# Two of thirteen rank rounds ahead of layer 0's picks, layer 2's norm finished slot by slot, the result stored through two queues

## The chip, the cores and the metric

The kernel runs on one core of a Trainium2 chip. A core has TensorE (PE in the profile; its weight loads are PEld), VectorE (DVE), ScalarE (ACT), GpSimd (POOL), SyncE (SP) and 16 DMA engines. Direct DMAs are issued here from SP and ACT, indirect ones (gathers and scatters by index) from POOL. The metric is the device time of one execution in microseconds; less is better. What a run gives for each kernel is a median of several executions.

## What is computed

A graph network with four layers on 3125 nodes of 256 features and 53125 edges (`src`, `dst`, a type and a weight each). Before each layer the node features `x` are normalised and passed through a relu, and the layer's result is added to `x`:

```
h = relu(layernorm(x));  x = x + L0(h)
h = relu(layernorm(x));  x = x + L1(h)
h = relu(layernorm(x));  x = x + L2(h)
h = relu(layernorm(x));  x = x + L3(h)
```

L0 multiplies by one weight, looks up two rows per node (its `src` and `dst` node), takes a softmax over 4 heads and mixes the heads. L1 sums the rows of the neighbours of each node and multiplies twice. L2 computes query, key and value, `enh = h + 0.1 * query_emb` times three weights, and attention over the edges, with a norm of its own. L3 is a second attention with small networks per edge.

## The kernel before

Node features lie in SBUF as `x_nodes`, 125 partitions of 25 nodes of 256 features (NR = 125, NB = 25). Each engine runs a program of its own in each phase, and the engines wait for one another by semaphores; the order of work is written out by hand. A phase ends with a barrier of all engines.

The first phase, `front`, does three things that depend little on each other:

- It sorts the edges by source. POOL writes the sorted records with 416 indirect DMAs (`scatter_records`, L255), 128 of them before layer 0's lookups and 288 behind them.
- It computes layer 0. DVE and PE make tables, SP stores them, and POOL gathers 2 x 25 blocks of rows from them, the picks (L468 and L470). DVE waits for all the picks and then computes the softmax and the mix (L727 to L746), copies layer 1's turned weights out of PSUM (L751), and takes the next norm (L140 to L762). ACT gives it an Exp (L825) and a Sqrt (L827).
- It ranks the edges by destination, in 52 blocks of 8 columns, four blocks to a round, thirteen rounds (`rank`). For each block PE, ACT and DVE take turns. PE adds histograms in eight steps (L532), and ACT copies each step back for the next one (L845). DVE then takes the carry (L777 to L780), makes the flags of the block after the next (L697, L699), which PE needs to turn them, and picks the hits of the block before (L768, L771). Round 0 is written out, rounds 1 to 12 run in a hardware loop with addresses from registers. All of `rank` stands behind the node work in the programs of DVE and of ACT.

The DVE program of `front` in the order of time is thus: layer 0's tables, a count of the destinations, the tiles' buckets (L599), the wait for the picks, layer 0's softmax and mix, the norm, thirteen rank rounds, the places (L794 to L800). POOL's is: 128 scatters, 50 picks, 288 scatters.

Layer 2's first phase begins on DVE with the norm of all the nodes at once: `center` takes the moments and subtracts the mean over 125 x 6400 elements (L148), and L1248 takes the relu and divides. Then `feed_products` runs five groups of five nodes. In a group DVE fills five slots (L1262), PE turns each of them (L212), DVE copies the turned ones (L237), and PE multiplies each with three weights (L221) while DVE takes the products (L1259 to L1261).

```python
def feed_products(dve, fill, take, slots, ps_turned, turned_slots, ps_product, sems, nw=1):
    ...
            dve.wait_ge(turned, at(g, TG, j + 1))
            fill(g * TG + j, slots[:, j, :]).then_inc(filled, 1)
```

The last phase ends with five steps on DVE, each of which finishes five nodes of every partition (L2111, L2113). Behind each step SP stores these nodes, 125 x 1280 values, 625 KB (L2006).

Of the kernel before, what the change touches and what calls it, by code (L numbers as in the profile page):

```python
# [5 lines left out]
ALU = mybir.AluOpType  # L6
# [53 lines left out]
TG = 5  # L60
BLK = 8
# [94 lines left out]
def since(ps, j, count):  # L156

    banks = ps.shape[1]
    return banks if j >= banks else min(count - k + j for k in range(count) if k % banks == j)

# [167 lines left out]
def front(nc, t, c, rec_src, rec_dst):  # L328


    with Phase(nc, "front") as phase:
# [145 lines left out]
        def _(pe):  # L477
# [40 lines left out]
            def rank(i):  # L518
                for n in range(4):
                    for j in range(BLK):  # L520
# [29 lines left out]
                        if n or not isinstance(i, int):  # L550
                            wait_for(pe, same_ready, at(i, 8, 2 * (n - 1) + half + 1))
                            add_earlier(i, (n - 1) % 4, j)
# [5 lines left out]
            each_round(pe, NBLK // 4, rank)  # L558
# [5 lines left out]
        def _(dve):  # L564
# [159 lines left out]
            buckets_of_tiles(1)  # L724
            dve.wait_ge(picked_ready, 2 * NB * 16)
# [23 lines left out]
            dve.wait_ge(w1_loaded, 64)  # L749
            dve.wait_ge(w1_turned, 1)  # L750
            dve.tensor_copy(w[:].rearrange("p k i d -> p (k i) d"), ps_turned[:, 0:4, 0:D]).then_inc(w1_ready, 1)  # L751
# [14 lines left out]
            def pick_hits(i, n):  # L766
                dve.wait_ge(hits_added, at(i, 4 * BLK, (n + 1) * BLK))
                dve.tensor_tensor(hits[:], ps_hits[:, n % 2, 0:BLK * 2 * NKEY].rearrange("p (j k b) -> p j k b", j=BLK, k=2),  # L768
                                  of_part[:, n % 4].unsqueeze(2).to_broadcast([128, BLK, 2, NKEY]), ALU.mult).then_inc(hits_picked, 1)
                dve.wait_ge(hits_picked, at(i, 4, n + 1))  # L770
                dve.tensor_reduce(slot_of[:, bass.ds(i * 4 * BLK + n * BLK, BLK)], hits[:], AX.XY, ALU.add).then_inc(slots_ready, 1)  # L771

            def rank(i):
                for n in range(4):
                    m = (n + 1) % 2
                    dve.wait_ge(hist_added, at(i, 4 * BLK, (n + 1) * BLK))
                    dve.tensor_scalar(carry[:], ps_nodes, float(BASE), float(BASE), ALU.is_ge, ALU.mult).then_inc(edge_step, 1)  # L777
                    dve.wait_ge(edge_step, at(i, 4, n + 1))
                    dve.tensor_tensor(base[:, m, 0, :], ps_nodes, carry[:], ALU.subtract).then_inc(edge_ready, 1)
                    dve.tensor_tensor(base[:, m, BLK, :], base[:, 1 - m, BLK, :], carry[:], ALU.add).then_inc(edge_ready, 1)  # L780
                    wait_for(dve, slots_ready, at(i, 4, n - 1))
                    make_flags(i, n, 2).then_inc(flags_made, 1)
                    if n or not isinstance(i, int):
                        dve.wait_ge(slots_ready, at(i, 4, n - 1)) if (n > 1 or not isinstance(i, int)) else None
                        pick_hits(i, n - 1)
            make_flags(0, 0, 0).then_inc(flags_made, 1)
            make_flags(0, 1, 0).then_inc(flags_made, 1)
            dve.sem_inc(edge_ready, 2)
            each_round(dve, NBLK // 4, rank)
# [12 lines left out]
        def _(act):  # L802
# [38 lines left out]
            def rank(i):  # L841
                for n in range(4):
                    for j in range(1, BLK):
                        act.wait_ge(hist_added, at(i, 4 * BLK, n * BLK + j))
                        act.copy(base[:, n % 2, j, :], ps_nodes).then_inc(base_ready, 1)  # L845
                        if j == 1 and (n or not isinstance(i, int)):
# [242 lines left out]
def layer_2_scores(nc, t, c, b, rec_dst):  # L1089
# [3 lines left out]
    with Phase(nc, "l2a") as phase:  # L1093
# [28 lines left out]
        nodes_ready, k_stored, others_ready = sem("nodes_ready"), sem("k_stored"), sem("others_ready")  # L1122
# [835 lines left out]
def layer_3_pool(nc, t, c, b, out):  # L1958
# [3 lines left out]
    with Phase(nc, "l3c") as phase:  # L1962
# [16 lines left out]
        x_ready, out_stored = sem("x_ready"), sem("out_stored")  # L1979
# [12 lines left out]
        def _(sp):  # L1992
# [10 lines left out]
            for g in range(NB // TG):  # L2003
# [3 lines left out]
            sp.wait_ge(out_stored, 16 * (NB // TG))  # L2007
# [20 lines left out]
        def _(act):  # L2028
# [14 lines left out]
            each_round(act, NIT, body)  # L2043

# [93 lines left out]
```

## Time and profile before

| | us |
|---|---|
| median of 3 runs | 4041.77 |
| lowest, highest | 4041.28, 4042.05 |
| the profiled execution | 4046.08 |
| its span, first to last instruction | 4044.3 |

Over the span DVE is busy 76% of the time, PE 67%, POOL 61% and ACT 54%. No engine is busy all the time, and the kernel is a row of stages with different limits. Such a profile is read by stages: where in a stage does the engine that ends it wait, and for whom. In the rows below, times are microseconds from the span's start. A row of a timeline has the start, the duration, the engine and line, the operation, what it writes and reads, how many instructions are merged in it, and in brackets how long the engine sat idle before it and what ended that.

### The profile page before, as it was taken

How to read it: one execution, taken by the hardware profiler on the slowest of the kernel's cores; microseconds unless marked ns; L12 is line 12 of the kernel's file. 1: busy time of each engine (PE TensorE's matmuls, PEld its weight loads, DVE VectorE, ACT ScalarE, POOL GpSimd, SP SyncE). 2: the span in 40 equal slices, each digit the busy share in tenths (PEclk: the TensorE clock that was granted, in tenths of full speed). 3: DMA queues.
4: the chain of work that ended last, by engine and by line, in shares of the span. 5: the costliest groups of instructions: out<-in, count | busy, mean ns of one | idle time of the engine just before them, and what ended most of it. 6: DMA issues, size and time to landing. Idle time of an engine off the chain costs nothing. (4 is left out here: it accounts for less than half of the span.)

```text
span 4044.3 us, 79158 instructions
## 1 busy us (share of the span) xinstructions
PE 2723.1 (67%) x13203; PEld 1849.0 (46%) x13204; DVE 3068.5 (76%) x8772; ACT 2182.2 (54%) x10013; POOL 2457.1 (61%) x2379
## 2 busy tenths in 40 slices
PE   0311466658888766999995766768767777757663
PEld 0210244434444445777774444445545555544442
DVE  6886544457777776999998888754279999988886
ACT  2000344458888800666663666312169999966663
POOL 0787777557777763777773555300067777756663
PEclk9955555579999987999997999989889999989998
DMA  2111100033333413666673555311178888855554
GB/s 72 27 17 25 34 2 1 1 114 103 101 101 102 91 30 97 204 201 202 207 205 94 161 158 161 86 53 57 54 211 247 253 249 250 250 166 154 154 152 119
DMA packets 247586, 502.10 MB, mean 124 GB/s; under 512 B 64306, under 2 KB 149529, under 8 KB 246524
## 3 DMA queue, kind: packets, MB, share of 16 engines
q0 software_dynamic: 133424, 358.39, 31.4%
q1 hardware_dynamic: 113930, 139.89, 11.0%
q10 hardware_dynamic: 170, 3.20, 0.2%
q14 instruction: 49, 0.40, 0.0%
q8 instruction: 13, 0.21, 0.0%
HBM read 415.67 MB, written 85.55 MB: 124 GB/s over the span
## 5 line engine op out<-in xcount | busy, mean ns | idle before, releaser
L255 POOL DMA_INDIRECT rec_src<-front_src_sorted,front_src_place x416 | 467.9, 1125 | 209.7 <-issue 129.8
L1914 PE MATMUL l3b_ps<-l_hid_src,l3b_sel_turned 126*128 x1760 | 445.3, 396 | 147.2 <-DVE l3b_hid L1945 147.2
L1889 ACT ACTIVATE l3b_hid<-l3b_hid 128x129 f32<-128x129 f32 x1760 | 519.9, 297 | 44.7 <-DVE l3b_hid L1951 42.1
L190 POOL DMA_INDIRECT l_rows<-tab_h,edge_others x440 | 419.1, 952 | 199.7 <-issue 125.1
L1914 PEld LDWEIGHTS l3b_ps<-l_hid_src,l3b_sel_turned 126*128 126x128 f32 x1760 | 319.3, 191 | 236.0 <-issue 198.3
L1871 POOL DMA_INDIRECT l3b_rows<-tab_dst,edge_others x275 | 318.8, 1159 | 118.7 <-issue 69.2
L2055 PE MATMUL l3c_ps<-l3c_weighted,l3c_sel 128*125 128x260 f32 x880 | 259.4, 429 | 149.5 <-ACT l3c_weighted L2036 84.7
L1499 POOL DMA_INDIRECT l2c_rows<-tab_kv,dst_pieces x220 | 208.3, 947 | 209.4 <-DVE l2c_weighted L1554 63.2
L1526 PE MATMUL l2c_ps<-l2c_weighted,l2c_sel 128*125 128x260 f32 x880 | 253.1, 413 | 119.4 <-DVE l_v L285 90.8
L2024 POOL DMA_INDIRECT l3c_rows<-tab_both,l_feats_at x275 | 264.3, 961 | 113.0 <-issue 57.1
L1889 ACT ACTIVATION_READ_ACCUMULATOR l3b_hid<-l3b_hid (+1 forms) x1760 | 328.4, 187 | 0.0
L1200 ACT ACTIVATE l2a_keys<-l2a_keys 128x64 f32<-128x64 f32 x880 | 213.8, 244 | 182.2 <-DVE l2a_keys L1316 182.2
L2040 ACT ACTIVATE l3c_weighted<-l3c_rows,l_score 128x64 f32<-128x64 f32 x880 | 233.4, 336 | 134.1 <-DMA l3c_rows<-tab_both,l_feats_at 132.9
L1511 ACT ACTIVATE l2c_weighted<-l2c_rows,l_score 128x64 f32<-128x64 f32 x880 | 232.9, 336 | 123.7 <-DMA l2c_rows<-tab_kv,dst_pieces 119.0
L1179 POOL DMA_INDIRECT l2a_rows<-tab_kv,edge_others x220 | 209.2, 951 | 130.5 <-issue 62.5
L1951 DVE SCALAR_TENSOR_TENSOR l3b_hid<-l3b_hid,l3b_a 128x516 f32<-128x516 f32 x440 | 286.5, 696 | 0.0
L918 ACT ACTIVATE l_lane_pieces<-l_lane_flags,dst_pieces 128x128 f16<-128x128 f16 x660 | 215.9, 390 | 112.0 <-DVE l_lane_flags L1007 112.0
L2055 PEld LDWEIGHTS l3c_ps<-l3c_weighted,l3c_sel 128*125 128x125 f32 x880 | 159.1, 200 | 249.6 <-DVE l3c_acc L285 184.3
L964 PE MATMUL l_ps<-l_rows,l_sel 128*125 128x257 f32 x880 | 233.9, 389 | 36.4 <-DMA l_rows<-tab_h,edge_others 35.1
L1526 PEld LDWEIGHTS l2c_ps<-l2c_weighted,l2c_sel 128*125 128x125 f32 x880 | 150.6, 191 | 221.7 <-DVE l_v L285 156.3
L1234 PE MATMUL l2a_ps<-l2a_q,l2a_k 125*128 x880 | 251.6, 409 | 0.0
L1231 PE MATMUL l2a_ps<-l2a_rel_wide,l2a_k 64*128 64x256 f32 x880 | 250.9, 406 | 0.0
(378 smaller groups left out, 7735.8 us busy)
## 6 DMA issues: line engine op xcount, KB each, us to landing
v_edges<-l2a_rows SPq DMA_DIRECT2D x110, 256.0 KB
l2c_rows<-v_edges SPq DMA_DIRECT2D x110, 256.0 KB
feats_edges<-l3b_rows_both SPq DMA_DIRECT2D x55, 256.0 KB
l3c_rows<-feats_edges SPq DMA_DIRECT2D x55, 256.0 KB
tab_both<-l3a_both_out SPq DMA_DIRECT2D x5, 1889.6 KB
l_rows<-tab_h,edge_others POOLq DMA_INDIRECT x440
feats_edges<-l3b_rows_both SPq DMA_DIRECT2D x55, 128.0 KB
l3c_rows<-feats_edges SPq DMA_DIRECT2D x55, 128.0 KB
```

What stands on the lines that cost most here:

```text
L190: pool.indirect_dma_start(rows(k, j), None, table, bass.IndirectOffsetOnAxis(ap=index[:, tile:tile + 1], axis=0)).then_inc(got[k], 16)
L255: pool.indirect_dma_start(rec, bass.IndirectOffsetOnAxis(ap=place[:, k:k + 1], axis=0), records[:, k, :], None).then_inc(group_done[n % 2] ...
L964: last = pe.matmul(ps_sum[:, k % 2 * UT + j, 0:D + 1], sel[:, k, j, 0:NR], rows[:, k, j, :], start=True, stop=True)
L1231: pe.matmul(ps[:, 4 + k % 2, j * D:(j + 1) * D], sel_turned[0:REL, k, j, 128:256], rel_wide[:].rearrange("r h d -> r (h d)"), start=True, ...
L1234: last = pe.matmul(ps[:, 2 + k % 2, j * D:(j + 1) * D], sel_turned[0:NR, k, j, 0:128], q[:, bass.ds(buckets[k * UT + j], 1), :].rearrange( ...
L1526: last = pe.matmul(ps[0:NR, k * UT + j, 0:D + H], sel[:, k, j, 0:NR], weighted[:, k, j, :], start=True, stop=True)
L1871: pool.indirect_dma_start(row_of(k, j), None, b["tab_both"] if (k, j) in BOTH else b["tab_dst"], bass.IndirectOffsetOnAxis(ap=c["other"][: ...
L1889: last = act.activation(units, units, ACT.Copy, accum_out=score[:, bass.ds((i * RING + k) * UT + j, 1), hd])
L1914: last = pe.matmul(ps[:, 2 + 2 * j + half, 0:HA // 2], sel_turned[0:NR + 1, k, j, :], hid_src[:, bass.ds(buckets[k * UT + j], 1), half * ( ...
L1951: dve.scalar_tensor_tensor(hid[:, k, j, :], hid[:, k, j, :], 0.0, a2[:], ALU.max, ALU.mult).then_inc(weighted, 1)
L2024: pool.indirect_dma_start(rows[:, k, j, :], None, b["tab_both"].rearrange("n (k w) -> (n k) w", w=FW), bass.IndirectOffsetOnAxis(ap=b["fea ...
L2055: last = pe.matmul(ps[0:NR, k * UT + j, 0:D + H], sel[:, k, j, 0:NR], weighted[:, k, j, :], start=True, stop=True)
```

## The change

It has three parts.

1. In `front`, two rounds of `rank` (RANK_EARLY = 2, eight blocks) are written out ahead of the wait for the picks, on PE, DVE and ACT; the loop runs rounds 2 to 12. On DVE the copy of layer 1's turned weights moves ahead of them too. On ACT the Exp and the Sqrt stand behind the early rounds.
2. In layer 2, `center` no longer writes `h`, and the pass behind it goes away. The fill of each slot computes `(x - mean) / std` for one node, waits for that, and writes `relu(h) + bias` into the slot. The relu of `h` itself is taken where the product is taken.
3. The result's groups 0, 2 and 4 are stored by SP, groups 1 and 3 by ACT.

```diff
+RANK_EARLY = 2
...
-            each_round(pe, NBLK // 4, rank)
+            for i in range(RANK_EARLY):
+                rank(i)
+            with pe.Fori(RANK_EARLY, NBLK // 4) as i:
+                rank(i)
...
             buckets_of_tiles(1)
...
+            dve.wait_ge(w1_loaded, 64)
+            dve.wait_ge(w1_turned, 1)
+            dve.tensor_copy(w[:].rearrange("p k i d -> p (k i) d"), ps_turned[:, 0:4, 0:D]).then_inc(w1_ready, 1)
+            make_flags(0, 0, 0).then_inc(flags_made, 1)
+            make_flags(0, 1, 0).then_inc(flags_made, 1)
+            dve.sem_inc(edge_ready, 2)
+            for i in range(RANK_EARLY):
+                rank(i)
             dve.wait_ge(picked_ready, 2 * NB * 16)
...
-            dve.wait_ge(w1_loaded, 64)
-            dve.wait_ge(w1_turned, 1)
-            dve.tensor_copy(w[:].rearrange("p k i d -> p (k i) d"), ps_turned[:, 0:4, 0:D]).then_inc(w1_ready, 1)
             center(step, c["x"][:], None, moments, stats, var_ready)
...
-            make_flags(0, 0, 0).then_inc(flags_made, 1)
-            make_flags(0, 1, 0).then_inc(flags_made, 1)
-            dve.sem_inc(edge_ready, 2)
-            each_round(dve, NBLK // 4, rank)
+            with dve.Fori(RANK_EARLY, NBLK // 4) as i:
+                rank(i)
...
-            act.wait_ge(logits_ready, 1)
-            act.activation(alpha[:, 1], alpha[:, 0], ACT.Exp).then_inc(exps_ready, 1)
-            act.wait_ge(var_ready, 1)
-            act.activation(stats[:, 2, :], stats[:, 1, :], ACT.Sqrt).then_inc(std_1_ready, 1)
...
-            each_round(act, NBLK // 4, rank)
+            for i in range(RANK_EARLY):
+                rank(i)
+            act.wait_ge(logits_ready, 1)
+            act.activation(alpha[:, 1], alpha[:, 0], ACT.Exp).then_inc(exps_ready, 1)
+            act.wait_ge(var_ready, 1)
+            act.activation(stats[:, 2, :], stats[:, 1, :], ACT.Sqrt).then_inc(std_1_ready, 1)
+            with act.Fori(RANK_EARLY, NBLK // 4) as i:
+                rank(i)
...
-            center(step, x[:], h[:], moments, stats, var_ready)
+            center(step, x[:], None, moments, stats, var_ready)
             dve.wait_ge(std_ready, 1)
             step(dve.reciprocal(stats[:, 2, :], stats[:, 2, :]))
-            step(dve.scalar_tensor_tensor(h[:], h[:], 0.0, wide(stats[:, 2, :]), ALU.max, ALU.mult))
...
-                    dve.tensor_tensor(h[:, n, :], h[:, n, :], bias[:, 4, :], ALU.add)
+                    dve.scalar_tensor_tensor(h[:, n, :], h[:, n, :], 0.0, bias[:, 4, :], ALU.max, ALU.add)
...
-            feed_products(dve, lambda n, slot: dve.tensor_tensor(slot, h[:, n, :], bias[:, 3, :], ALU.add),
+            def fill(n, slot):
+                dve.tensor_scalar(h[:, n, :], x[:, n, :], stats[:, 0, bass.ds(n, 1)], stats[:, 2, bass.ds(n, 1)],
+                                  ALU.subtract, ALU.mult).then_inc(normed, 1)
+                dve.wait_ge(normed, n + 1)
+                return dve.scalar_tensor_tensor(slot, h[:, n, :], 0.0, bias[:, 3, :], ALU.max, ALU.add)
+            feed_products(dve, fill,
...
-            for g in range(NB // TG):
+            for g in range(0, NB // TG, 2):
                 sp.wait_ge(x_ready, g + 1)
                 nodes = slice(g * TG, (g + 1) * TG)
                 sp.dma_start(out.rearrange("(p b) d -> p b d", b=NB)[:, nodes, :], x[:, nodes, :]).then_inc(out_stored, 16)
...
+            for g in range(1, NB // TG, 2):
+                act.wait_ge(x_ready, g + 1)
+                nodes = slice(g * TG, (g + 1) * TG)
+                act.dma_start(out.rearrange("(p b) d -> p b d", b=NB)[:, nodes, :], x[:, nodes, :]).then_inc(out_stored_1, 16)
+            act.wait_ge(out_stored_1, 16 * 2)
```

On DVE in `front`, behind the buckets of the second sort, the program before goes straight to the picks (`front_alpha` and `front_arena<-front_arena,front_alpha` are layer 0's softmax and mix):

```order
L599 TENSOR_SCALAR bucket<-front_ps 128x448
L727 TENSOR_TENSOR front_alpha<-front_arena,front_picked_left 125x100
L728 SCALAR_TENSOR_TENSOR front_alpha<-front_alpha 125x100
L729 TENSOR_REDUCE front_alpha<-front_alpha 125x25
L731 TENSOR_TENSOR front_alpha<-front_alpha 125x100
```

In the changed program the buckets are followed by the copy of the weights, two sets of flags, and then eight blocks of rank work. Here is that place, down to the flags of the first block (`front_carry`, `front_base`) and of the second:

```order
L607 TENSOR_SCALAR bucket<-front_ps 128x448
L755 COPY w_l<-front_ps 128x1024
L705 TENSOR_TENSOR front_arena<-front_iota_h,front_pos_h 128x1024
L707 TENSOR_TENSOR front_of_part<-front_iota_h,front_part_h 128x208
L705 TENSOR_TENSOR front_arena<-front_iota_h,front_pos_h 128x1024
L707 TENSOR_TENSOR front_of_part<-front_iota_h,front_part_h 128x208
L744 TENSOR_SCALAR front_carry<-front_ps 128x26
L746 TENSOR_TENSOR front_base<-front_ps,front_carry 128x26
L747 TENSOR_TENSOR front_base<-front_base,front_carry 128x26
L705 TENSOR_TENSOR front_arena<-front_iota_h,front_pos_h 128x1024
L707 TENSOR_TENSOR front_of_part<-front_iota_h,front_part_h 128x208
```

What moved: the copy, 10 sets of flags and eight blocks stand ahead of the picks on DVE; the hits of the eighth block (L735, L738) are followed by layer 0's softmax (L763, which was L727). On ACT, the Exp and the Sqrt now stand between the early rounds and the loop (`front_same`, `front_base` belong to `rank`):

```order
L846 ACTIVATE front_same<-front_ps 128x512
L852 CAST front_base<-front_ps 128x26
L866 ACT_TABLE_LOAD
L866 ACTIVATE front_alpha<-front_alpha 125x100
L868 ACT_TABLE_LOAD
L868 ACTIVATE front_stats<-front_stats 125x25
L869 UNCONDITIONAL_BRANCH
L869 ISA
L852 CAST front_base<-front_ps 128x26
```

So ACT cannot begin block 8, the first of the loop, before the Sqrt of the norm is done. On DVE in layer 2, from the norm of all the nodes to the fill of one slot, the program before has (`l_out` is h, `l2a_rows` holds the slots):

```order
L148 TENSOR_TENSOR l_out<-x_nodes,l2a_stats 125x6400
L1247 RECIPROCAL l2a_stats<-l2a_stats 125x25
L1248 SCALAR_TENSOR_TENSOR l_out<-l_out,l2a_stats 125x6400
L1250 TENSOR_SCALAR l2a_rel_wide<-l2a_rel 64x256
L1251 TENSOR_SCALAR l2a_bias<-l2a_bias 125x256
L1252 MEMSET l_score 128x1792
L230 UNCONDITIONAL_BRANCH
L230 ISA
L1262 ISA
L1262 TENSOR_TENSOR l2a_rows<-l_out,l2a_bias 125x256
```

and now, where the second instruction of the fill (L1279) waits for the first (L1276):

```order
L1261 RECIPROCAL l2a_stats<-l2a_stats 125x25
L1263 TENSOR_SCALAR l2a_rel_wide<-l2a_rel 64x256
L1264 TENSOR_SCALAR l2a_bias<-l2a_bias 125x256
L1265 MEMSET l_score 128x1792
L235 UNCONDITIONAL_BRANCH
L235 ISA
L1276 ISA x2
L1276 TENSOR_SCALAR l_out<-x_nodes,l2a_stats 125x256
L1279 SCALAR_TENSOR_TENSOR l2a_rows<-l_out,l2a_bias 125x256
```

There are 25 slots, so 25 instructions and 25 such waits are added, and the two passes over 125 x 6400 elements are gone.

## Rows read from the trace of the kernel before

**Rows 1.** Timeline of DVE in `front`, from the buckets to the first rank flags.

```profile
344.72 0.62 DVE L599 TENSOR_SCALAR bucket<-front_ps 128x448 int32<-128x448 f32 x1 [1.95 <-PE front_ps L500]
...
372.19 0.26 DVE L727 TENSOR_TENSOR front_alpha<-front_arena,front_picked_left 125x100 f32<-125x100 f32 x1 [26.84 <-DMA front_picked_left<-tab_left,front_row_idx]
...
403.57 1.23 DVE L751 COPY w_l<-front_ps 128x1024 f32<-128x1024 f32 x1
...
416.16 8.28 DVE L757 TENSOR_SCALAR front_arena<-x_nodes,front_stats 125x256 f32<-125x256 f32 x25
...
435.41 1.23 DVE L697 TENSOR_TENSOR front_arena<-front_iota_h,front_pos_h 128x1024 f16<-128x1024 f16 x1 [0.16 <-DVE x_nodes L762]
436.55 0.37 DVE L699 TENSOR_TENSOR front_of_part<-front_iota_h,front_part_h 128x208 f16<-128x208 f16 x1
```

**Rows 2.** Waits of DVE, 340 to 820 us: total, times, longest.

```profile
DVE front_carry L777 <- PE front_ps L532: 210.6, 52, 4.4
```

**Rows 3.** Timeline of DVE in the rank rounds, to the next phase.

```profile
455.67 0.18 DVE L777 TENSOR_SCALAR front_carry<-front_ps 128x26 f32<-128x26 f32 x1 [3.91 <-PE front_ps L532]
...
455.88 0.18 DVE L779 TENSOR_TENSOR front_base<-front_ps,front_carry 128x26 f16<-128x26 f32 x1
...
462.62 0.19 DVE L777 TENSOR_SCALAR front_carry<-front_ps 128x26 f32<-128x26 f32 x1 [3.91 <-PE front_ps L532]
...
491.39 0.18 DVE L777 TENSOR_SCALAR front_carry<-front_ps 128x26 f32<-128x26 f32 x1 [4.05 <-PE front_ps L532]
...
808.34 0.18 DVE L777 TENSOR_SCALAR front_carry<-front_ps 128x26 f32<-128x26 f32 x1 [4.05 <-PE front_ps L532]
...
816.70 0.07 DVE L993 MEMSET l_rows<- 128x8 f32 x1 [1.34 <-PEq L118]
```

**Rows 4.** Timeline of PE, before the picks' wait.

```profile
344.61 1.97 PE L506 MATMUL front_ps<-ident,edge_records 128*128 128x128 f32 x8
```

**Rows 5.** Timeline of POOL: last pick, last scatter of `front`.

```profile
369.22 1.20 POOL L470 DMA_INDIRECT front_picked_left<-tab_left,front_row_idx  x1 [0.31 <-issue]
...
783.59 0.96 POOL L255 DMA_INDIRECT rec_src<-front_src_sorted,front_src_place  x1 [0.30 <-issue]
```

**Rows 6.** Group of POOL's scatters, 470 to 815 us: busy, mean, idle.

```profile
L255 POOL DMA_INDIRECT rec_src<-front_src_sorted,front_src_place x218 | 246.4, 1130 | 69.2 <-issue 69.2
```

**Rows 7.** DMA issues, 780 to 790 us: count, median from issue to landing.

```profile
rec_src<-front_src_sorted,front_src_place POOLq DMA_INDIRECT x3, 2.1
```

**Rows 8.** Timeline of DVE and ACT at layer 2's start.

```profile
1464.04 0.22 ACT L1185 ACTIVATE l2a_stats<-l2a_stats 125x25 f32<-125x25 f32 x1 [53.00 <-DVE l2a_stats L145]
...
1464.06 6.82 DVE L148 TENSOR_TENSOR l_out<-x_nodes,l2a_stats 125x6400 f32<-125x6400 f32 x1
...
1471.27 6.83 DVE L1248 SCALAR_TENSOR_TENSOR l_out<-l_out,l2a_stats 125x6400 f32<-125x6400 f32 x1
...
1516.01 1.76 DVE L1262 TENSOR_TENSOR l2a_rows<-l_out,l2a_bias 125x256 f32<-125x256 f32 x5
```

**Rows 9.** Timeline of PE: products of groups 2 and 3 of layer 2.

```profile
1518.42 13.12 PE L221 MATMUL l2a_ps<-l2a_w,l2a_keys 128*125 128x256 f32 x60
...
1535.29 14.30 PE L221 MATMUL l2a_ps<-l2a_w,l2a_keys 128*125 128x256 f32 x60
```

**Rows 10.** Stretch of layer 2: busy by engine, PEclk, DMA share, GB/s.

```profile
1535.00:1537.00 2.00, 2.00 (x7) 1.62 (x7) 1.06 (x4) 0.00 (x0) 1.70 (x2) 0.50 0.39 105
```

**Rows 11.** Timeline of DVE: an instruction that waits for the one before.

```profile
4005.46 0.43 DVE L285 TENSOR_TENSOR l3c_acc<-l3c_acc,l3c_ps 125x260 f32 x1 [0.21 <-DVE l3c_acc L285]
```

**Rows 12.** DMA queues, 13 to 27 us: packets, MB, share of 16 engines.

```profile
q10 hardware_dynamic: 70, 1.79, 29.8%
...
q1 hardware_dynamic: 70, 0.10, 1.9%
```

**Rows 13.** Stretch of the result's store: busy, PEclk, DMA share, GB/s.

```profile
4034.00:4036.00 2.00, 0.00 (x0) 0.00 (x0) 0.00 (x0) 0.00 (x0) 0.00 (x0) 0.50 0.31 125
```

**Rows 14.** Waits of SP's queue, 3900 to 4045 us: total, times, longest.

```profile
SPq L115 <- DMA out_x<-x_nodes: 18.7, 1, 18.7
```

More of the change, by code:

```diff
@@ L159, in since, with first @@
     return banks if j >= banks else min(count - k + j for k in range(count) if k % banks == j)
+def first(i):
+    return isinstance(i, int) and i == 0
 def each_round(eng, rounds, body):
@@ L549, in rank @@
                             last.then_inc(same_ps, 1)
-                        if n or not isinstance(i, int):
+                        if n or not first(i):
                             wait_for(pe, same_ready, at(i, 8, 2 * (n - 1) + half + 1))
@@ L724, in _, with pick_hits, rank @@
             buckets_of_tiles(1)
+            def pick_hits(i, n):
+                dve.wait_ge(hits_added, at(i, 4 * BLK, (n + 1) * BLK))
+                dve.tensor_tensor(hits[:], ps_hits[:, n % 2, 0:BLK * 2 * NKEY].rearrange("p (j k b) -> p j k b", j=BLK, k=2),
+                                  of_part[:, n % 4].unsqueeze(2).to_broadcast([128, BLK, 2, NKEY]), ALU.mult).then_inc(hits_picked, 1)
+                dve.wait_ge(hits_picked, at(i, 4, n + 1))
+                dve.tensor_reduce(slot_of[:, bass.ds(i * 4 * BLK + n * BLK, BLK)], hits[:], AX.XY, ALU.add).then_inc(slots_ready, 1)
+            def rank(i):
+                for n in range(4):
+                    m = (n + 1) % 2
+                    dve.wait_ge(hist_added, at(i, 4 * BLK, (n + 1) * BLK))
+                    dve.tensor_scalar(carry[:], ps_nodes, float(BASE), float(BASE), ALU.is_ge, ALU.mult).then_inc(edge_step, 1)
+                    dve.wait_ge(edge_step, at(i, 4, n + 1))
+                    dve.tensor_tensor(base[:, m, 0, :], ps_nodes, carry[:], ALU.subtract).then_inc(edge_ready, 1)
+                    dve.tensor_tensor(base[:, m, BLK, :], base[:, 1 - m, BLK, :], carry[:], ALU.add).then_inc(edge_ready, 1)
+                    wait_for(dve, slots_ready, at(i, 4, n - 1))
+                    make_flags(i, n, 2).then_inc(flags_made, 1)
+                    if n or not first(i):
+                        dve.wait_ge(slots_ready, at(i, 4, n - 1)) if (n > 1 or not first(i)) else None
+                        pick_hits(i, n - 1)
+            dve.wait_ge(w1_loaded, 64)
[6 more added lines that the diff above has]
+                rank(i)
             dve.wait_ge(picked_ready, 2 * NB * 16)
@@ L764, in _ @@
             dve.sem_inc(h_ready, 1)
[L766 to L785, printed above, removed]
-            make_flags(0, 0, 0).then_inc(flags_made, 1)
-            make_flags(0, 1, 0).then_inc(flags_made, 1)
-            dve.sem_inc(edge_ready, 2)
-            each_round(dve, NBLK // 4, rank)
+            with dve.Fori(RANK_EARLY, NBLK // 4) as i:
+                rank(i)
             dve.wait_ge(slots_ready, NBLK - 1)
@@ L845, in rank @@
                         act.copy(base[:, n % 2, j, :], ps_nodes).then_inc(base_ready, 1)
-                        if j == 1 and (n or not isinstance(i, int)):
+                        if j == 1 and (n or not first(i)):
                             take_same(i, n - 1, 1)
@@ L1121, in layer_2_scores @@
         w_loaded, dstep, var_ready, std_ready = (sem(n) for n in ("w_loaded", "dstep", "var_ready", "std_ready"))
-        nodes_ready, k_stored, others_ready = sem("nodes_ready"), sem("k_stored"), sem("others_ready")
+        normed, nodes_ready, k_stored, others_ready = sem("normed"), sem("nodes_ready"), sem("k_stored"), sem("others_ready")
         dense = [sem(n) for n in ("filled", "turned", "turned_taken", "multiplied", "product_taken")]
@@ L1978, in layer_3_pool @@
             sem(n) for n in ("sel_ready", "weights_ready", "weighted_ready", "weighted_1", "summed", "added"))
-        x_ready, out_stored = sem("x_ready"), sem("out_stored")
+        x_ready, out_stored, out_stored_1 = sem("x_ready"), sem("out_stored"), sem("out_stored_1")
         got = [sem(f"got{k}") for k in range(RING)]
@@ L2006, in _ @@
                 sp.dma_start(out.rearrange("(p b) d -> p b d", b=NB)[:, nodes, :], x[:, nodes, :]).then_inc(out_stored, 16)
-            sp.wait_ge(out_stored, 16 * (NB // TG))
+            sp.wait_ge(out_stored, 16 * 3)
         @block.gpsimd
```

## The prediction

> **What bounds the kernel now.** I read the timeline of DVE in `front` first. After the buckets at 345.34 us DVE idles 26.84 us for the picks, works on layer 0 and its norm until 435.25, and only then makes the first flags [rows 1]. Next come the waits of DVE: in the ranks it waits 52 times for PE, 210.6 us in sum, at most 4.4 us each [rows 2]. A rank block is thus a chain through PE and ACT with DVE's 3.0 us of work behind it, 6.95 us long in the round written out and (808.34 - 491.39) / 44 = 7.20 us in the loop [rows 3]. DVE ends `front`: the next phase starts 1.34 us behind it, at 816.70 [rows 3], while POOL's last scatter was issued at 783.59 [rows 5] and landed about 2.1 us later [rows 7]. So POOL has 30 us of slack there, which the changed order may use up.
>
> In layer 2, DVE runs two whole passes of 6.82 and 6.83 us before the first slot, and nobody else has work [rows 8]. Behind them the groups are bound by PE's products [rows 9]. At the end of the program the store runs at 125 GB/s with a share of 0.31 of 16 DMA engines [rows 13], and SP waits 18.7 us for it [rows 14].
>
> **Part 1, DVE's side.** The copy of the weights needs PE's turned weights, ready at 344.61 + 1.97 = 346.58 [rows 4]. It takes 1.23 us [rows 1], so the first flags begin at 347.8 instead of 435.41. Before, the first flags at 435.41 led to the carry of block 7 at 491.39, and DVE's work behind a carry is 3.0 us (a pitch of 6.95 with 3.91 of idle time in it), so eight blocks took until 494.4, 59.0 us. Round 1 is now written out as round 0 was, which saves 4 x (7.20 - 6.95) = 1.0. The early rounds take 58.0 and end at 405.8. Before, the picks were there at 372.19 [rows 1]. Five pairs of flags now fall beside their issue and cost POOL 0.92 us each (below), which makes them 376.8: 29 us of margin, so no wait for them is left. The node work, 372.19 to 435.25 without the copy (63.1 - 1.2), is 61.9 us and ends at 467.7.
>
> ACT's and PE's part of block 8 begins when the Sqrt of the norm is done, some 19 us before the node work ends (the norm's 25 instructions begin at 416.16, [rows 1]), so its carry can be taken at once, which saves one wait of 4.0 us [rows 3]. Carry 8 is then at 467.9 and carry 51, 43 pitches of 7.20 later, at 777.6 instead of 808.34: 30.7 us earlier. Checked as a sum: the idle 26.8 goes, the wait for PE and the copy's place cost 1.2, the wait of block 8 gives 4.0 and four blocks written out instead of looped give 4 x 0.25 = 1.0. If block 8 still waits, 4.0 of it are lost.
>
> **Part 1, POOL's side.** In the ranks POOL issues 218 scatters of 1.13 us in 315.6 us [rows 6], 1.448 us a piece. Undisturbed ones stand at 0.96 + 0.30 = 1.26 us [rows 5]. The excess is 218 x 0.19 = 41 us over 43.8 blocks: 0.92 us for each pair of flags (1.23 + 0.37 us, [rows 1]). Before, 50 of the 54 pairs lay ahead of POOL's end; now all 54 do. POOL ends 3.7 us later: landing at 783.59 + 2.1 + 3.7 = 789.4. DVE's end would be at 784.6 (816.70 - 1.34 - 30.7). POOL ends `front`, and what is late next is the barrier behind its last scatter: the next phase starts at 789.4 + 1.3 = 790.7, a gain of 26.0. The bounds are 30.7 (the disturbance was due to something else and goes) and 24 (the price of two more pairs).
>
> The Trainium skill, page "SBUF — State Buffer", the box on the trap that DVE blocks DMA, says that GpSimd cannot write the descriptors of its DMAs while DVE runs an operation in a mode with two ports, and that the one waits for the whole of the other. The rows show 0.92 us of 1.60 us per pair. By the rule in full POOL would be the bound by much more; that is the rival of the other sign below.
>
> **Part 2.** Removed: 6.82 + 6.83 = 13.7 us [rows 8]; the reciprocal between stays. ACT's Sqrt of 0.22, hidden under the first pass until now [rows 8], is uncovered: +0.3. Added per slot: one instruction of 125 x 256 elements, 8.28 / 25 = 0.33 us in a row of them [rows 1], 0.43 with its wait [rows 11], and the gap behind a wait on DVE's own result, between 0.03 (L777 ends at 455.85, L779 starts at 455.88, [rows 3]) and 0.21 [rows 11]. Taken between: 0.43 + 0.05 = 0.48, since both instructions of a slot are small and the next slot's does not wait. 25 x 0.48 = 12.0; bounds 25 x 0.36 = 9.0 and 25 x 0.72 = 18 (0.43 + 0.21, and 0.08 more where the second fill, 1.76 / 5 = 0.35 before, loses its overlap [rows 8]). All of it is on the path, for PE has no slot to turn meanwhile. Then the clock: group 3's products took 14.30 us instead of 13.12 [rows 9], where the granted clock was 0.50 for a while after PE had idled [rows 10]. Longer fills idle PE longer, and up to three more groups may get that, 1.2 to 1.4 us each: 0 to 4.2, taken 2.4. Sum: -13.7 + 0.3 + 12.0 + 2.4 = +1.0; ends -4.4 and +8.8.
>
> **Part 3.** The store's share is 0.31, five sixteenths: five engines run full, the other eleven have nothing, and 18.7 us of wait is their backlog [rows 13, 14]. Does a second queue open more engines? Near the start two queues hold work at once: each sends 70 packets, and their shares, 29.8% and 1.9%, sum to the same 31.7% [rows 12]. I take it that they share the same five engines. Gain 0; ends +1 (a wait of ACT more at the end) and -2 (a smoother tail).
>
> The Trainium skill, page "DMA: Bandwidth & Descriptors", section "Issuing engines are not separate DMA queues", says that DMAs from several engines end up on the same 16 DMA engines and save only the time to issue them. It speaks against this part. In "Why a DMA increments its semaphore by 16 and not by 1" it adds that the number of engines is the largest up to 16 that divides the outer dimension, and that they are the lowest ones: 125 partitions give five, and the same five for both queues. The row's share of 0.31 agrees.
>
> **The sum.** -26.0 + 1.0 + 0 = -25.0 against the profiled execution: 4046.08 - 25.0 = 4021.1. Its span is 1.8 us shorter, and it lies 0.1% above the median of the runs, so in their terms 4021.1 x 4041.77 / 4046.08 = 4016.8, called 4017. A measurement of this kernel tells about 0.2%, 8 us, from no change.
>
> **The rivals.**
> - As forecast, POOL ends `front`: 4017, own range 4012 to 4022. Chance 0.60. For it: POOL's pace in the ranks is steady over 218 scatters.
> - DVE ends `front`, POOL has more air than I give it: 4.7 us less, 4012. Chance 0.15. For it: the picks' stretch of POOL may be disturbed less by flags than the scatters are. Against it: a pair is a pair.
> - The fill is dear: 18 us and three slow groups, layer 2 at +8.8, 4025 (with a little from `front`, up to 4027). Chance 0.13. For it: rows 10 show the clock falling already.
> - The second queue gets other engines: the backlog of 18.7 us halves, 4017 - 9 = 4008. Chance 0.05. Against it: rows 12.
> - The change doesn't do what it says: some input of the first rank blocks is not ready at 347.8, or layer 0's rows come late, and 18 us of the idle time stay: 4035. Chance 0.04.
> - Slower: a pair of flags holds POOL for its whole 1.60 us once the early blocks lie beside the picks. Then 54 x 0.68 = 37 us are added, POOL lands at 826, and `front` ends 11 us later than before: 4057 in the profile's terms with layer 2, 4053 in the median's. Chance 0.03. It decides from 0.92 + (815.4 - 789.4) / 54 = 1.40 us per pair. Against it: 0.92 was measured on the same instructions.
>
> **How the numbers follow.** The first three cases hold 0.88 and span 4012 to 4027; I take 4009 at the lower end because layer 2's lower end (5.4 below what I took) and the store's tail lie below the first two cases. What is left out is the second queue's full gain, the change without effect, and the slower case: 0.12. Faster by over 0.2% are the first four, 0.93; within it the fifth, 0.04; slower the last, 0.03.
>
> **What would show it.** On DVE no wait for the picks is left, and the first flags stand at 348; the early rounds end near 406; the first carry of the loop stands right behind the norm, near 468, with no idle time ahead of it; 43 pitches of 7.2 follow. POOL's last pick is near 374 and its last scatter near 787, DVE is done near 785, and the next phase's first instruction waits for a DMA and stands at 791. In layer 2 five fills take about 4.2 us instead of 1.76, the first products start about 11 us earlier (13.4 less five times 0.48), and PEclk falls at the start of more groups. The store still has a share of 0.31 and ends 18 to 19 us behind the last issue. I am wrong if DVE still idles ahead of the picks, if POOL's pace in the ranks is above 1.6 us, if a slot's fill takes over 1 us, or if the store's share goes above 0.4.

## The result and the profile after

| | us |
|---|---|
| before, median of 19 runs | 4041.36 |
| changed, median of 19 runs | 4031.01 (4014.24 to 4038.73) |
| ratio | 0.9973, interval 0.9965 to 0.9981 |
| the changed kernel's profiled execution | 4023.88 (span 4022.1) |

The change gains 0.27%, 11 us (8 to 14). The forecast was 4017, 24 us below the medians of before, in a range of 4009 to 4027; the median lies 4 us above that range. The two profiled executions differ by 22 us, twice what the medians do: the one of before was 5 us above its median, the one after 7 us below. So the traces are compared stretch by stretch below, and over many executions.

DVE in `front`, timeline (columns as in [rows 1]):

```profile
347.42 0.62 DVE L607 TENSOR_SCALAR bucket<-front_ps 128x448 int32<-128x448 f32 x1 [1.95 <-PE front_ps L505]
349.42 1.23 DVE L755 COPY w_l<-front_ps 128x1024 f32<-128x1024 f32 x1 [1.37 <-PE front_ps L511]
...
405.26 0.19 DVE L744 TENSOR_SCALAR front_carry<-front_ps 128x26 f32<-128x26 f32 x1 [3.91 <-PE front_ps L537]
...
408.21 0.25 DVE L763 TENSOR_TENSOR front_alpha<-front_arena,front_picked_left 125x100 f32<-125x100 f32 x1
...
470.35 0.18 DVE L744 TENSOR_SCALAR front_carry<-front_ps 128x26 f32<-128x26 f32 x1 [0.32 <-DVE x_nodes L795]
...
780.05 0.18 DVE L744 TENSOR_SCALAR front_carry<-front_ps 128x26 f32<-128x26 f32 x1 [4.08 <-PE front_ps L537]
...
786.74 0.33 DVE L811 TENSOR_SCALAR dst_tile<-front_quot 128x330 f32<-128x330 f32 x1
792.81 0.07 DVE L1007 MEMSET l_rows<- 128x8 f32 x1 [5.74 <-PEq L119]
```

This execution reaches the buckets 2.7 us later than the one of before [rows 1], ahead of anything that was changed. With that taken off, each row stands within 0.3 us of the forecast: the copy, block 7's carry, no idle time left at the picks, the first carry of the loop right behind the norm, the last carry at 780.05. Only the last row is off. DVE is done at 787.07 and then idles 5.74 us instead of 1.34 [rows 3]. POOL's last scatter:

```profile
784.08 0.96 POOL L260 DMA_INDIRECT rec_src<-front_src_sorted,front_src_place  x1 [0.30 <-issue]
```

In the trace's own records of POOL a DRAIN begins at 786.42 and lasts 5.29 us; then the barrier follows. In the kernel before the same DRAIN, also 5.29 us, stood at 785.93, and DVE's work hid it. So POOL ends `front`, as forecast, but by its drain, which the profile's views leave out and the forecast did too.

Layer 2. Two fills on DVE, and PE's turns and products in groups 0, 1 and 4 (columns as in [rows 9]):

```profile
1447.48 0.41 DVE L1276 TENSOR_SCALAR l_out<-x_nodes,l2a_stats  x1
1447.93 0.43 DVE L1279 SCALAR_TENSOR_TENSOR l2a_rows<-l_out,l2a_bias 125x256 f32<-125x256 f32 x1
1448.27 0.41 DVE L1276 TENSOR_SCALAR l_out<-x_nodes,l2a_stats  x1
```

```profile
1451.58 15.39 PE L226 MATMUL l2a_ps<-l2a_w,l2a_keys 128*125 128x256 f32 x60
...
1472.95 14.95 PE L226 MATMUL l2a_ps<-l2a_w,l2a_keys 128*125 128x256 f32 x60
...
1531.23 2.97 PE L217 MATMUL l2a_ps<-ident,l2a_rows 125*128 125x125 f32 x8 [2.06 <-DVE l2a_rows L1279]
1534.64 0.68 PE L217 MATMUL l2a_ps<-ident,l2a_rows 125*128 125x125 f32 x2 [0.43 <-DVE l2a_keys L242]
1535.11 14.60 PE L226 MATMUL l2a_ps<-l2a_w,l2a_keys 128*125 128x256 f32 x60
```

A slot takes 1448.27 - 1447.48 = 0.79 us; 0.35 + 0.48 = 0.83 was forecast. But every group now looks like the slow one of [rows 9]: 15.4 to 14.6 us of products where three groups of five took 13.12. The stretches around the groups' starts (busy by engine, then PEclk):

```profile
1466.00:1473.00 7.00, 3.94 (x16) 2.08 (x15) 6.24 (x18) 0.00 (x0) 5.17 (x7) 0.77 0.23 60
1487.00:1496.00 9.00, 5.98 (x21) 3.65 (x20) 7.05 (x20) 0.00 (x0) 6.88 (x7) 0.68 0.27 72
1508.00:1517.00 9.00, 6.16 (x19) 3.74 (x18) 7.21 (x20) 0.00 (x0) 1.93 (x2) 0.66 0.25 73
1529.00:1538.00 9.00, 6.24 (x18) 3.95 (x18) 6.92 (x19) 0.00 (x0) 0.00 (x0) 0.63 0.25 79
```

Within such a stretch PE's clock is at the lower of its two levels, 1.2 GHz, where a row reads 0.50:

```profile
1491.00:1494.00 3.00, 2.31 (x9) 1.19 (x8) 2.93 (x9) 0.00 (x0) 2.39 (x3) 0.50 0.40 110
```

In the kernel before, stretches of the same width around the starts of groups 1 and 2 read 1.00, that of group 4 too, and that of the slow group 3 0.81:

```profile
1499.00:1508.00 9.00, 7.87 (x39) 6.54 (x40) 7.21 (x22) 0.00 (x0) 6.67 (x7) 1.00 0.33 92
1516.00:1525.00 9.00, 8.21 (x41) 6.82 (x42) 7.20 (x22) 0.00 (x0) 6.41 (x7) 1.00 0.36 96
```

The store, a stretch with both queues at work, and SP's wait at the end:

```profile
3998.00:4003.00 5.00, 0.00 (x0) 0.00 (x0) 4.93 (x12) 0.00 (x0) 0.00 (x0) 0.50 0.32 120
```

```profile
SPq L116 <- DMA out_x<-x_nodes: 16.5, 1, 16.5
```

The share is still five sixteenths [rows 13].

These pieces do not account for everything. Two phases far behind `front`, in which not a line was changed (layer 2's last, `l2c`, and the loop of layer 3's last, `l3c`), came out 10 us longer and 8 us shorter. The experiments are largely about that.

### The profile page after: what moved, and what is told of

Its sections match the earlier page's. It is cut to its first block and busy times, and to the rows that moved or that the text cites. A ratio compares the mean times of both kernels' runs of the same rounds, so it can differ in the third digit from the quotient of the medians.

```text
span 4022.1 us, 79083 instructions
## 1 busy us (share of the span) xinstructions
PE 2724.7 (68%) x13203; PEld 1851.4 (46%) x13204; DVE 3061.9 (76%) x8795; ACT 2180.4 (54%) x10013; POOL 2445.0 (61%) x2379
## 5 line engine op out<-in xcount | busy, mean ns | idle before, releaser
L2078 PE MATMUL l3c_ps<-l3c_weighted,l3c_sel 128*125 128x260 f32 x880 | 246.1, 414 | 155.5 <-DVE l3c_sel L251 50.6
```

What stands on the lines that cost most here:

```text
L2078: last = pe.matmul(ps[0:NR, k * UT + j, 0:D + H], sel[:, k, j, 0:NR], weighted[:, k, j, :], start=True, stop=True)
```

## The experiments

Ratios are to the kernel before, run on the same chip. Theory P, formed from the first four, is that the place of the code in an engine's program sets how long a loop takes to jump back, and by that how long its phase lasts.

**The parts alone, and the change again.** The edits are the three parts of the diff, one at a time.

```diff
 e1_front:  RANK_EARLY = 2 and what belongs to it; layer 2 and the store as before
 e2_fill:   center(step, x[:], None, ...) and the new fill only
 e3_store:  groups 1 and 3 of the result on ACT's queue only
 e4_again:  the changed kernel
```

> Part 1 alone (the early rank rounds). Theory 1, stages add up: front ends 24 us earlier than in the kernel before (POOL's last scatter and its drain of 5.3 us end it) and nothing else moves, so -24 us, ratio 0.994. Theory 2, the trace of the changed kernel was a lucky execution and the early rounds give only what the medians show, because something behind front gets slower in most executions: -11 us or less, ratio 0.997.

> Part 2 alone (layer 2's norm finished in the fill). Theory 1, what its own stretch in the trace shows: products end 5.5 us later relative to the phase's start, because all five groups of products now start at a granted clock of 0.50 and last 14.6 to 15.4 us instead of 13.1: +5.5 us, ratio 1.0014. Theory 2, it costs what is missing between the front's gain and the medians: +12 to +15 us, ratio 1.003 to 1.004, with the further loss in later phases. As forecast before the result: +1 us.

> Part 3 alone (result stored from two queues). If both queues share the same five DMA engines: the share stays at 0.31 and the end comes at most 2 us earlier, ratio 0.9995 to 1.000. If the second queue had engines of its own: share above 0.4 and -9 us, ratio 0.998.

> The changed kernel itself once more, beside its parts on the same chip. If stages add up and the first medians were low by chance: -20 us, ratio 0.995. If the first medians stand: -11 us, ratio 0.9973, and the sum of the three parts alone is either -11 too (then one part is dearer than its trace) or -20 (then the parts disturb one another). Its profile gives a second set of phase lengths: phases behind layer 2's first one differed by -10 to +10 us between the two traces at hand; if that is chance, they come out otherwise here.

Measured: e1_front 0.9942 (0.9929 to 0.9955), -23 us; e2_fill 1.0020 (1.0008 to 1.0031), +8 us; e3_store 0.9994 (0.9985 to 1.0003), no difference to be told; e4_again 0.9967 (0.9954 to 0.9979), -13 us. The front's gain is real, part 2 is a loss, and the change's first median stands. The parts sum to -23 + 8 - 2 = -17, some 8 us either way by their intervals, which leaves room for -13.

The phase lengths of these traces fell into two families. `l2c` took 412 to 415 us without part 1 and 420 to 425 with it, every time. In the trace's records of the sequencers one thing differs plainly there: the time from a loop's branch to the next instruction at its top, the jump back.

**Is it the place of the code?** First without any change of work:

```diff
 e5_pad, on the kernel before
+            for _ in range(32):
+                dve.sem_inc(pad_dve, 1)
             dve.wait_ge(picked_ready, 2 * NB * 16)
...
+            for _ in range(59):
+                act.sem_inc(pad_act, 1)
             act.wait_ge(logits_ready, 1)
```

> The kernel before, with 32 semaphore increments added on DVE ahead of its wait for the picks and 59 on ACT ahead of its Exp, where both engines idle, so that all later code of these two engines stands that much further back, about as far as one rank round written out moves it. No work is changed. Theory P (place of the code): with part 1 in the kernel, the jump back of the loop of layer 2's last phase took 0.307 us on DVE instead of 0.191 and 0.226 on ACT instead of 0.155, that of layer 3's last phase 0.191 instead of 0.273 and 0.155 instead of 0.238, and these phases came out 8 to 12 us longer and 9 to 13 us shorter; the same values and lengths (near 423 and 431 us instead of 412 and 442) are expected here. Theory N (the phase lengths vary by chance or by what front leaves behind): jumps and lengths stay as in the kernel before, 412 and 442. In both the total is within 4 us of the kernel before.

Then part 1 with no displacement:

```diff
 e7_early1, on e1_front
-RANK_EARLY = 2
+RANK_EARLY = 1
```

> Part 1 with one early round instead of two. Round 0 was written out before too, so the code has the same length as in the kernel before. One round takes 28 us, the idle time before the picks is 26.8 us, so as much of it is filled: front ends 23 to 26 us earlier, at POOL's last scatter and its drain of 5.3 us. Theory P: no loop moves, so the phases of layer 2 and layer 3 stay at 412 and 442 us. Theory N: they come out like those of part 1 with two rounds, 424 and 430. Total -22 to -25 us by both.

And the displacement only where it helps:

```diff
 e9_late, on e7_early1, in layer_3_pool
+            for _ in range(59):
+                act.sem_inc(pad_act, 1)
             act.wait_ge(shifted_ready, 1)
...
+            for _ in range(8):
+                dve.sem_inc(pad_dve, 1)
             dve.wait_ge(tops_ready, 1)
...
+            for _ in range(24):
+                dve.sem_inc(pad_dve, 1)
             dve.wait_ge(exp_ready, 1)
```

> Part 1 with one early round (code as long as before), and the 32 and 59 added semaphore increments on DVE and ACT only in the last phase, where both wait for other engines. Theory P: the loop of layer 2's last phase keeps its short jumps (0.191 and 0.155 us) and its 412 to 415 us, and that of layer 3's last phase gets the short ones too (0.191 and 0.155) and comes down from 438 to 442 to about 431 us. Total: -23 of front, -9 more, -32 us, ratio 0.992. Rival, the shifts act through something else that happens earlier in the program: the last phase stays at 438 or above and the total at -23 us.

Measured: e5_pad 0.9999 (0.9988 to 1.0009); e7_early1 0.9945 (0.9927 to 0.9963), -22 us; e9_late 0.9923 (0.9908 to 0.9937), -31 us. From the traces, median us of a jump on DVE and on ACT, and the length of the phase `l2c` and of the adding loop in `l3c` (first to last addition on DVE); each loop jumps back 53 times:

| kernel | l2c: DVE, ACT | length | l3c: DVE, ACT | length |
|---|---|---|---|---|
| before | 0.191, 0.155 | 412.3 | 0.273, 0.238 | 376.9 |
| e1_front | 0.307, 0.226 | 424.7 | 0.191, 0.155 | 368.0 |
| changed | 0.309, 0.226 | 422.8 | 0.191, 0.155 | 369.4 |
| e5_pad | 0.307, 0.226 | 422.2 | 0.191, 0.155 | 369.3 |
| e7_early1 | 0.191, 0.155 | 414.3 | 0.273, 0.238 | 376.8 |
| e9_late | 0.191, 0.155 | 415.2 | 0.191, 0.155 | 368.9 |
| e13_after1 (below) | 0.191, 0.155 | 414.2 | 0.273, 0.238 | 378.9 |
| e10_latepipe (below) | 0.317, 0.155 | 429.4 | 0.287, 0.155 | 371.6 |
| e12_best (below) | 0.191, 0.155 | 418.6 | 0.288, 0.155 | 374.8 |

What theory P says of the jumps and of the direction of the lengths held in all three: code that is only moved turns both loops over, part 1 without displacement leaves them alone, and the displacement put behind `l2c` gives the good value in both. The sizes are near: 53 x (0.116 + 0.071) = 10 us for `l2c`, where 8.2 were measured (mean 422.4 of the five traces with both long jumps, 414.2 of seven with both short; e12_best, an eighth, took 418.6); 53 x (0.082 + 0.083) = 9 us for `l3c`, where 7.5 were.

That the place of the code sets these two lengths is shown, for e5_pad changes nothing else. That it does so by the jumps alone is not. With only DVE's jump long in `l3c` (0.287, three traces) its loop is 3 us longer than with both short, not 53 x 0.096 = 5. In layer 1's loop the moved code shortened ACT's jump from 0.25 or 0.26 to 0.155 us, 5 us over 53 jumps, and the loop came out 2 us longer (mean 548.2 in six traces, 546.2 in nine). In the loop of layer 3's phase before the last DVE's jump went from 0.191 to 0.273 in three traces, and its length stayed (614.8 for 615.5). So a longer jump need not cost time, and something else of the place may.

In the totals the displacement does not stand clear: the intervals of e7_early1 and e9_late overlap, and the gain of the last is read from the length of `l3c` (376.8 to 368.9). The profile itself hints at it only in the idle time before a loop's first instruction. DVE's waits of which the profile names no other engine, in `l3c`, before and in e9_late (total, times, longest):

```profile
DVE l3c_sel L246 <- issue: 22.5, 26, 0.9
```

```profile
DVE l3c_sel L251 <- issue: 2.5, 4, 0.8
```

The Trainium skill, page "Runtime: NRT & Kernel Launch", section "Instruction fetch mechanics", says that a jump to code outside the two resident pages has to fetch it by a DMA. That is not what happens here: the queues that carry instructions move 49 and 13 packets in the kernel before, and 50 and 13 in e5_pad, over more than two hundred jumps that changed their length.

**What part 2 costs in company, and a better form of it.**

```diff
 e8_nofill: the changed kernel with layer 2 as before (parts 1 and 3)
 e6_pipe, on e8_nofill: center(step, x[:], None, ...), and
+            def normalise(n):
+                dve.tensor_scalar(h[:, n, :], x[:, n, :], ...).then_inc(normed, 1)
+            for n in range(TG):
+                normalise(n)
...
+                for p in range(TG * 3):
+                    dve.wait_ge(multiplied, at(g, TG * 3, TG * 3 + p + 1))
+                    take_product(g * TG + p // 3, p % 3, ...).then_inc(product_taken, 1)
+                    if ahead and p % 3 == 0:
+                        normalise(g * TG + p // 3 + TG)
```

> The changed kernel without part 2 (parts 1 and 3 together). If part 2 costs in company what it cost alone (+8 us): 13 us plus 8, -21 to -25 us, ratio 0.994 to 0.995. If the parts disturb one another: between -11 and -16 us.

> The changed kernel, but each node is normalised one group ahead, in the 0.35 to 0.39 us in which DVE waits for PE's next product, so that a fill is one instruction again (0.35 us each) and only the first five normalisations (1.7 us) stand ahead of the first slot. Theory: the two passes of 13.7 us go and the products' pitch comes back to 16.7 us a group, as the clock is granted earlier when PE idles less between groups: layer 2's products end 10 to 12 us earlier than in the kernel before, and the total is 10 us below that of parts 1 and 3, near -33 us. Rival: PE's clock still falls at each group's start (pitch over 19 us), and it is no better than parts 1 and 3.

```diff
 e11_batch, on e2_fill: the five normalisations in a row, then five fills
+                for j in range(TG):
+                    dve.tensor_scalar(h[:, n, :], x[:, n, :], ...).then_inc(normed, 1)
+                for j in range(TG):
+                    dve.scalar_tensor_tensor(slots[:, j, :], h[:, g * TG + j, :], ...).then_inc(filled, 1)
```

> Part 2 with the five normalisations of a group in a row ahead of its five fills, so that no fill waits for the instruction just before it. Nothing else of the kernel before is changed. If the wait of each slot is what part 2's extra time comes from, a group's fills take 3.4 us instead of 4.0 and the groups' pitch falls from 20.9 to 20.3 us at most. If it is the time in which PE idles and the clock that then falls, PE idles for as long as before ahead of each group, the products still take 14.6 us, and the pitch stays within 0.3 us of 20.9 or rises. In both cases the total is slower than the kernel before by 4 to 9 us.

Measured: e8_nofill 0.9951 (0.9936 to 0.9967), -20 us; e6_pipe 0.9928 (0.9914 to 0.9943), -29 us; e11_batch 1.0010 (0.9999 to 1.0021), +4 us, too little to tell from no change. In company part 2 thus costs 7 us (-13 for -20), about what it cost alone; the medians show no disturbance between the parts. e6_pipe is 9 us below e8_nofill, where 10 were expected. PE's groups 1 and 2 in e6_pipe, and groups 1 and 4 in e11_batch:

```profile
1463.53 1.36 PE L217 MATMUL l2a_ps<-ident,l2a_rows 125*128 125x125 f32 x8 [1.69 <-DVE l2a_rows L1285]
1465.12 0.43 PE L217 MATMUL l2a_ps<-ident,l2a_rows 125*128 125x125 f32 x2 [0.23 <-DVE l2a_keys L1289]
1465.39 13.12 PE L226 MATMUL l2a_ps<-l2a_w,l2a_keys 128*125 128x256 f32 x60
...
1482.05 13.12 PE L226 MATMUL l2a_ps<-l2a_w,l2a_keys 128*125 128x256 f32 x60
```

```profile
1493.62 1.36 PE L212 MATMUL l2a_ps<-ident,l2a_rows 125*128 125x125 f32 x8 [3.21 <-DVE l2a_rows L1270]
1495.21 0.56 PE L212 MATMUL l2a_ps<-ident,l2a_rows 125*128 125x125 f32 x2 [0.23 <-DVE l2a_keys L1274]
1495.57 14.71 PE L221 MATMUL l2a_ps<-l2a_w,l2a_keys 128*125 128x256 f32 x60
...
1556.27 15.08 PE L221 MATMUL l2a_ps<-l2a_w,l2a_keys 128*125 128x256 f32 x60
```

With the normalisation in DVE's gaps, PE idles 1.69 us ahead of a group as before, the products of three groups take 13.12 us (of the first and the last 14.2 and 14.4), the mean pitch from group to group is 17.0 us, and the last product ends 101.3 us into the phase instead of 112.4. DVE takes the products there by the same instructions as in the changed kernel, so it is not these that made the products slow. In e11_batch no fill waits for the instruction before it, but PE idles 3.21 us in one piece, and the products take 14.7 to 15.1 even where the turning still ran at full speed. The mean pitch is 17.35 us before, 20.9 in the changed kernel and 20.0 in e11_batch, and its last product ends at 114.2 us, 4 us earlier than with part 2's fill. So the expectation by the clock alone (within 0.3 us of 20.9) missed, and the one by the slots' waits (20.3 at most) held: they cost 0.9 us a group. But 2.65 us a group stay, PE's longer pause (3.21 for 1.69) and the products that follow it at the lower clock.

**All that helped together, and the change without displacement.**

```diff
 e10_latepipe: e9_late with e6_pipe's layer 2
 e12_best: e10_latepipe, with DVE's 32 increments in front instead of in layer_3_pool
 e13_after1, on the changed kernel
-RANK_EARLY = 2
+RANK_EARLY = 1
```

> The same, and layer 2's nodes normalised one group ahead. Layer 2's products end near 101 us into their phase instead of 112, -11 us more: -43 us, ratio 0.9895, if no loop gets a longer jump by the code that the last group adds on DVE. With two early rounds that code made DVE's jump in layer 2's second loop 0.294 instead of 0.197 and layer 3's last 0.287 instead of 0.191; each such jump costs 4 to 6 us: then -33 to -38.

> One early round, layer 2's nodes normalised one group ahead, the result through one queue; 32 semaphore increments on DVE in front (so that the code behind stands as with two early rounds, where layer 2's last loop jumped in 0.191 us), none on ACT until the last phase, 59 there. Expected by the place of the code: layer 2's last phase with 0.191 and 0.155 us a jump, 412 to 416 us; layer 3's last with DVE at 0.287 and ACT at 0.155, 432 to 436 us; front 792, layer 2's products end at 101 us. Sum: -23 of front, -11 of layer 2, -5 of the last phase: -39 us, ratio 0.9903. If the two loops' lengths do not follow their jumps, -33 or less.

> The changed kernel with one early round instead of two and nothing else changed: the code behind front then stands where it stood before. Its sum by the pieces measured so far: -23 of front, +6 of layer 2's products, +1 of the store, 0 of the loops' places (412 to 415 us and 437 to 443 us): -16 us, ratio 0.996. If the parts cost more in company than in their stretches, for a reason that is not the place of the code, it comes out at -11 us as the changed kernel did.

Measured: e10_latepipe 0.9944 (0.9930 to 0.9958), -23 us; e12_best 0.9910 (0.9897 to 0.9924), -36 us; e13_after1 0.9950 (0.9936 to 0.9963), -20 us. e10_latepipe's products end at 101.5 us as hoped, but the code of the group written out put DVE's jump in `l2c` at 0.317 and in `l3c` at 0.287, and the gain was lost again, more than the 33 to 38 us that were expected allow for: `l2c` took 15 us longer than with the short jump, of which 53 x 0.126 = 7 would be the jump; the rest is open. For e12_best the two jumps came out as expected, and its ratio is the lowest of all, though its interval overlaps those of e6_pipe and e9_late. Its `l2c` took 418.6 us, not the 412 to 416 expected, so here too the two jumps are not all that sets that length: e6_pipe had 0.191 and 0.226 there and 418.7. The interval of e13_after1, 15 to 26 us, holds the 16 of its pieces and leaves out the 11 of the rival.

## Why the prediction was wrong

Two steps failed. In layer 2 the term for PE's clock was sized too small (2.4 us forecast, 6.2 found), and in `front` POOL's drain of 5.29 us ahead of the barrier was left out. It also had no term for what moved code does to loops. The rest of the mechanism held; 24 to 25 us were forecast and 11 to 13 found. Means over all traces that share the edit (for `front`, with one early round or two):

| piece | forecast | found |
|---|---|---|
| end of front (the barrier) | -26.0 | -23.2: 793.2 (10 traces) for 816.4 (5) |
| layer 2's products end, into their phase | +1.0 | +5.8: 118.2 (4) for 112.4 (7) |
| behind the last step on DVE, the store | 0 | +0.3: 17.9 (6) for 17.6 (9) |
| l2c, displaced | not seen | +8.2 |
| l3c's loop, displaced | not seen | -7.5 |
| sum | -25.0 | -16.4 |

**Front, DVE's side.** Right to 0.3 us, as the rows above show: the start of the early rounds, their 58 us, no wait for the picks, the cover for block 8's wait.

**Front, POOL's side.** Right that POOL becomes the last. Two sizes were off, in opposite directions. The later flags delay its last scatter by 2.0 us and not 3.7 (mean 785.2 in the ten traces, from 783.1 to 787.2; 783.2 in the five). Of these 2.0 us 0.5 stand already ahead of the first pick, the picks take 1.0 longer, and the scatters behind them 0.5. The price of a pair was right for scatters: in the ranks of the kernel before, 42 scatters beside a pair of flags took 1.83 us on the mean and the other 172 took 0.96. (By the prediction's own figures, 41 / 43.8, it is 0.94 us and not 0.92.) It was too high for the picks, where four to five pairs would have cost about 4. That the flags, TENSOR_TENSOR rows, run in a mode with two ports, as the rule set beside that price wants, no trace shows. And "the next phase starts at 789.4 + 1.3" took for the step behind POOL's landing what had been measured behind DVE; the drain of 5.29 us was left out. The mean of ten gives 785.2, 2.3 to the drain, 5.3 for it and 0.4 to the barrier: 793.2. The rival in which DVE decides and that in which a pair of flags holds POOL for 1.60 us both fell.

**Layer 2, the step that failed most.** The fill was right (0.79 us a slot for 0.83). The term "up to three more groups may get that, 1.2 to 1.4 us each: ... taken 2.4" was mis-sized. Against the trace before, the first product starts 10.1 us earlier in the phase (11 forecast), the four stretches between groups are 9.4 us longer in sum (9.6 forecast for all the fills behind the first group), and the products of the five groups sum to 74.3 us for 68.1: +6.2 instead of +2.4. All five are slow, where only the first and group 3 were. The three others cost 1.5 to 1.8 us each and not 1.2 to 1.4, 4.9 in sum, and the two that were slow already grew by 1.3, so even the bound of 4.2 was passed. The rows to see it by were there: group 3 went to the lower clock with PE's usual 1.69 us of idle time. Behind such a pause 7 of 40 later groups were slow, over ten traces and at most one in each; behind the 2.05 us and the slower turns of part 2 all 16 of four traces were, and behind the 3.21 us of e11_batch all four.

**The store.** Nothing gained, as forecast. The single trace shows 17.7 us behind DVE's last step instead of 19.9, but with one queue it was 15.4 to 16.3 us in five executions and 19.3 to 20.0 in four, and 17.7 to 18.0 with two in all six. Here two queues made the end steadier, not earlier.

**Loops that moved.** The prediction had no term for it, and as a sum it happens to be small, +0.7. In either phase alone it is some three quarters of the whole measured gain of the change.

**What stays open.** The pieces sum to -16.4, the medians give -10.9 (-7.7 to -14.1) and -13.3 (-8.5 to -18.6). e13_after1, with the same three parts and no displacement, came out at -20 (-15 to -26), where its pieces give -17. Single executions of the changed kernel differ by up to 24 us, of e13_after1 by 19, and the part of layer 2's phase behind the products, which nothing touched, took from 602 to 613 us. So 3 to 6 us of the changed kernel are not assigned to any stretch. That the parts disturb one another in some further way was neither shown nor excluded, and why the place of the code changes a loop's jump and length stays open too.

## What to carry to other kernels

Before an engine's idle time is filled, look at what else ends the stage and add all that this engine still has to do there, the drain behind its last indirect DMA too. Work that is cut up to fit PE's slots can lengthen PE's pauses, and here a pause cost its own length plus the products at the lower clock; the same work put into DVE's waits for products turned +6 us into -11. And when code is written out ahead of hardware loops, compare the phases that were not touched: here two of them had gained or lost 8 us, and 91 instructions in an idle place kept the gain without the loss. Read their lengths and not only their jumps.

## What the runs showed of the hardware beyond that

- The jump back of a hardware loop took from 0.191 to 0.317 us on DVE and from 0.155 to 0.263 us on ACT for the same loop or a like one, in `l2c` and `l3c` the same value within 2 ns at nearly each of its jumps, and often another one after 32 or 59 instructions had been put ahead of it. On PE the median was 0.266 to 0.274 us in all kernels, on SP 0.164.
- POOL's drain at the end of `front` lasted 5.29 us in each of 15 traces, of ten kernels in which it ended the phase and five in which it did not. At the end of other phases of the kernel before it lasted 2.84, 8.40 and 10.84 us.
